# Self attention's queries, keys and values made inside its steps, in small rings, in a one-core decoder kernel

## The chip, the cores and the metric

One core of one Trainium2 chip. The metric is the device time of the whole program in microseconds; several executions are taken and the median stands. All arithmetic is float32.

## The reference, cut to what matters

A decoder layer on x of shape (32, 64, 256): 32 sequences of 64 tokens, 2048 tokens in all.

```python
# 1. self attention, 16 heads of 16, alibi bias, soft cap, causal
q, k, v = split(x @ Wq.T + bq), split(x @ Wk.T + bk), split(x @ Wv.T + bv)
scores = 30.0 * tanh((q @ k.T + slopes * rel) / sqrt(16) / 30.0)
probs = softmax(where(causal, scores, -inf))
x = layernorm(x + (probs @ v) @ Wo.T + bo)
# 2. cross attention to ctx_512 (32, 64, 64) as keys and values, 32 query heads, 8 key heads of 8, no projections
x = layernorm(x + softmax(qh @ kh.T / sqrt(8)) @ vh)
# 3. mixture of 64 experts, top 6, and a shared one
x = layernorm(x + routed(x) + shared(x))
```

## The kernel before

The 2048 tokens are 16 tiles of 128 rows (two sequences each). Each engine has a program of its own, written out by hand, and the engines meet at semaphores; an engine runs its instructions in program order. Stages: self attention (a loop over the tiles), cross attention with the routing and most of the shared expert (a second loop), the tables of the routed blocks, the loop over blocks of 128 routed rows with the experts' weights in a ring of four slots (`wring`), and the final sums and norm.

**Self attention.** `self_step(i)` runs on TensorE, ScalarE and VectorE for i from -3. In step i TensorE multiplies probabilities and values of tile i (L740), makes one 512-column piece of a key or query projection (`qk_chunk`, L697, bank 2), transposes the context of tile i (L755), makes the values of one tile (`v_tile`, L703, bank 3), multiplies by Wo (L772) and makes the scores of tile i+2 (`scores_of`, L729). VectorE adds the bias to the scores of tile i+1 (L1071), divides the context of tile i (L1083, L1085), masks tile i+1 (L1091), and does the residual and norm statistics (L1095 to L1105); ScalarE does tanh and exp (L552, L555), moves the context (L560), and moves the projections out of PSUM (`qk_in`, L527 and L532; `v_in`, L539). GpSimd does the Newton steps of the norm. Every four tiles VectorE adds the output bias to the input rows (`with_bias`, L1064).

The projections of the first four tiles are made ahead of the steps, in all eight banks (`qk_chunk(0, m, m)`, `v_tile(j, 4 + j)`); those of the other twelve in the steps -3 to 8. Steps 9 to 15 have none. Keys lie whole in `reg_qk`, values of all tiles in `reg_v`, and queries, spread over the heads by a mask (`qdiag`), in two buffers of 512 tokens. `reg_v` is cleared by VectorE at the start (L1022).

**Cross attention.** Its keys are loaded by DMA into one of two buffers `xkeys`, 16 small transfers a tile, issued by SyncE (`key_tile`, L346); a tile's load waits until the scores of the tile two before it are made. The zeros around the keys are set once: GpSimd clears the first buffer, in `wring`, at its step 8 (L471), when the context values have been read out of it, and VectorE the second one, in `reg_qk`, at step 14 (L1109). On ScalarE's queue four large transfers zero the accumulators in HBM (`zero_rows`, L628). After the last scores SyncE loads the weights of the first four experts into `wring` (`weights`, L368 and L369):

```python
            sp.wait_ge(xs_mm, KC * NT)
            for e in range(WS):
                weights(e, e)
            set_rows(2)
```

and the blocks' loop begins when the tables are made.

## Time and profile before

| | us |
|---|---|
| median of 3 runs | 766.16 (761.43 to 774.07) |
| the profiled execution | 767.37 |
| its span, first to last instruction | 765.6 |
| mean granted clock of TensorE | 0.951 of full |
| busy in the span: TensorE, VectorE, GpSimd, ScalarE | 689.2, 505.9, 387.5, 288.2 |

The page of the profile gives averages over the whole span; the change touches the first 330 us, so the stages must be read one by one, and in each of them the order of the instructions on every engine. Numbers of lines are those of the kernel before.

### The profile page before, as it was taken

How to read it: one execution, taken by the hardware profiler on the slowest of the kernel's cores; microseconds unless marked ns; L12 is line 12 of the kernel's file. 1: busy time of each engine (PE TensorE's matmuls, PEld its weight loads, DVE VectorE, ACT ScalarE, POOL GpSimd, SP SyncE). 2: the span in 40 equal slices, each digit the busy share in tenths (PEclk: the TensorE clock that was granted, in tenths of full speed). 3: DMA queues.
4: the chain of work that ended last, by engine and by line, in shares of the span. 5: the costliest groups of instructions: out<-in, count | busy, mean ns of one | idle time of the engine just before them, and what ended most of it. 6: DMA issues, size and time to landing. Idle time of an engine off the chain costs nothing.

```text
span 765.6 us, 17442 instructions
## 1 busy us (share of the span) xinstructions
PE 689.2 (90%) x4568; PEld 453.6 (59%) x4569; DVE 505.9 (66%) x1645; ACT 288.2 (38%) x584; POOL 387.5 (51%) x509
## 2 busy tenths in 40 slices
PE   6999877589899999987899999999999999999674
PEld 3555544256656657654667666666766766666421
DVE  6577765569998887746466666666666666666436
ACT  3767723145566665631122222222222222222102
POOL 3045432213677677675156656655656555555320
PEclk9999975689999999999899999999999999999998
DMA  8533330031552532523389888988898898988784
GB/s 236 168 118 119 117 125 0 15 104 37 172 178 88 190 104 102 179 94 125 95 199 223 188 213 196 217 215 199 213 216 200 210 213 189 210 191 160 201 250 160
DMA packets 96714, 123.01 MB, mean 161 GB/s; under 512 B 11040, under 2 KB 76800, under 8 KB 96512
## 3 DMA queue, kind: packets, MB, share of 16 engines
q1 hardware_dynamic: 38608, 56.76, 21.8%
q0 software_dynamic: 23616, 30.69, 21.6%
q10 hardware_dynamic: 34416, 34.66, 17.1%
q8 instruction: 36, 0.59, 0.3%
q14 instruction: 38, 0.31, 0.1%
HBM read 71.33 MB, written 50.73 MB: 159 GB/s over the span
## 4 chain that ended last, share of the span: by engine, by line
PE 70%; DVE 10%; issue 6%; DMA 4%; ACT 4%; POOL 3%; SPq 2%; DVEq 1%; POOLq 0%; ACTq 0%
PE ps L955 19%; PE ps L974 14%; PE ps L965 6%; PE ps L831 4%; PE ps L945 4%; PE ps L840 3%; PE ps L800 3%; PE ps L820 3%; PE ps L697 3%; PE ps L772 2%; PE ps L809 2%; DVE prob L1071 2%; PE ps L729 2%; POOL rows_d L485 2%; DMA acc_d<-reg_q,toks 1%
## 5 line engine op out<-in xcount | busy, mean ns | idle before, releaser
L506 POOL DMA_INDIRECT acc_d<-reg_q,toks x132 | 206.6, 1565 | 168.1 <-DVE reg_q L1311 150.0
L955 PE MATMUL ps<-wring,reg_q 128*128 x528 | 181.0, 466 | 1.8 <-DVE reg_q L1281 1.8
L974 PE MATMUL ps<-wring,reg_q 88*128 x528 | 137.2, 382 | 0.6 <-ACT reg_q L661 0.6
L974 PEld LDWEIGHTS ps<-wring,reg_q 88*128 88x128 f32 x528 | 99.8, 191 | 37.9 <-issue 5.6
L485 POOL DMA_INDIRECT rows_d<-x_sb,slot x96 | 93.4, 973 | 38.2 <-issue 27.3
L955 PEld LDWEIGHTS ps<-wring,reg_q 128*128 128x128 f32 x528 | 91.2, 193 | 30.6 <-issue 3.0
L661 ACT ACTIVATE reg_q<-ps 88x256 f32<-88x256 f32 x132 | 50.0, 379 | 135.9 <-PE ps L965 114.0
L665 ACT ACTIVATE reg_q<-ps 128x176 f32<-128x176 f32 x132 | 41.9, 317 | 141.1 <-PE ps L955 141.1
L1281 DVE COPY reg_q<-ps 128x256 f32<-128x256 f32 x132 | 56.0, 425 | 49.8 <-PE ps L945 45.9
L1311 DVE TENSOR_SCALAR reg_q<-ps,wcol 128x256 f32<-128x256 f32 x132 | 63.9, 484 | 32.8 <-PE ps L974 32.7
L1291 DVE TENSOR_TENSOR reg_q<-reg_q,ps 128x176 f32<-128x176 f32 x132 | 44.6, 338 | 50.2 <-ACT reg_q L665 49.8
L105 POOL TENSOR_SCALAR ltmp<-lmv 128x1 f32<-128x1 f32 x32 | 8.7, 273 | 114.7 <-DVE lmv L1105 81.4
L965 PE MATMUL ps<-ident,reg_q 128*88 128x128 f32 x264 | 55.9, 294 | 7.0 <-issue 4.3
L965 PEld LDWEIGHTS ps<-ident,reg_q 128*88 128x88 f32 x264 | 22.0, 123 | 50.2 <-DVE reg_q L1291 45.2
L945 PE MATMUL ps<-ident,reg_q 128*128 128x128 f32 x264 | 50.8, 275 | 0.0
L831 PE MATMUL ps<-reg_v,wsgu_sb 128*128 128x512 f32 (+1 forms) x96 | 44.0, 602 | 0.8 <-DVE off L1187 0.8
L820 PEld LDWEIGHTS ps<-xval,prob 128*64 128x64 f32 x1024 | 33.2, 140 | 18.5 <-ACT prob L589 15.3
L583 ACT ACTIVATE reg_v<-reg_v 128x1024 f32<-128x1024 f32 x32 | 33.7, 1053 | 20.3 <-DVE reg_v L1122 20.1
L1120 DVE TENSOR_REDUCE xmax<-ps 128x16 f32<-128x1024 f32 x32 | 39.2, 1224 | 1.6 <-PE ps L800 1.4
L1122 DVE TENSOR_TENSOR reg_v<-ps,xmax 128x1024 f32<-128x1024 f32 x32 | 39.2, 1224 | 1.1
L820 PE MATMUL ps<-xval,prob 128*64 128x18 f32 x1024 | 36.4, 214 | 2.5 <-ACT prob L589 2.2
L108 POOL TENSOR_SCALAR ltmp<-lrs,ltmp 128x1 f32<-128x1 f32 x96 | 32.9, 343 | 9.7
(208 smaller groups left out, 1045.2 us busy)
## 6 DMA issues: line engine op xcount, KB each, us to landing
wring<-in_wgu SPq DMA_DIRECT2D x64, 352.0 KB
reg_q<-rows_d ACTq DMA_DIRECT2D x134, 136.0 KB, 3.1
wring<-in_wdn SPq DMA_DIRECT2D x64, 176.0 KB
rows_d<-pad ACTq DMA_DIRECT2D x4, 2176.0 KB, 8.7
acc_d<-pad ACTq DMA_DIRECT2D x4, 1664.0 KB, 7.5
reg_qk<-acc_d SPq DMA_DIRECT2D x8, 512.0 KB, 8.8
acc_d<-reg_q,toks POOLq DMA_INDIRECT x132, 4.7
xT_sb<-in_xT SPq DMA_DIRECT2D x4, 512.0 KB, 7.0
```

What stands on the lines that cost most here:

```text
L485: g.indirect_dma_start(out=rows_d[:, :], out_offset=bass.IndirectOffsetOnAxis(ap=slot[:, 8 * j + k:8 * j + k + 1], axis=0), in_=x_sb[:, j, ...
L506: g.indirect_dma_start(out=acc_d[:, :], out_offset=bass.IndirectOffsetOnAxis(ap=toks[:, q:q + 1], axis=0), in_=y_sb[:, q, :], in_offset=No ...
L661: a.activation(actT[0:FH, r, :], ps[0:FH, 4 + r, 0:2 * P], ACT.Copy).then_inc(b_actT, 1)
L820: last = mm(ps[b * S:(b + 1) * S, 6, (8 * c + n) * 18:(8 * c + n + 1) * 18], xpT[:, c, n * P + b * S:n * P + (b + 1) * S], xval[:, 2 * i + ...
L831: last = mm(ps[0:m, bank + u, :], wsgu_sb[:, k, u * SF + f0:u * SF + f0 + m], x2T[:, k, n * N512:(n + 1) * N512], start=(k == 0), stop=(k ...
L945: last = pe.transpose(ps[:, r, c * P:(c + 1) * P], xg[:, q, c * P:(c + 1) * P], ident[:])
L955: last = mm(ps[:, 2 + r, 0:2 * F], xgT[:, r, c * P:(c + 1) * P], wring[:, bass.ds(w_slot * W_SLOT + c * 2 * F, 2 * F)], start=(c == 0), st ...
L965: last = pe.transpose(ps[0:FH, 4 + r, c * P:(c + 1) * P], act[:, r, c * FH:(c + 1) * FH], ident[:])
L974: last = mm(ps[:, 6 + r, 0:D], actT[0:FH, r, c * P:(c + 1) * P], wring[0:FH, bass.ds(slots[0] * W_SLOT + WGU + c * D, D)], start=(c == 0), ...
L1281: v.tensor_copy(xgT[:, r, :], ps[:, r, 0:D]).then_inc(b_xgT, 1)
L1291: v.tensor_tensor(act[:, r, :], gate[:, r, :], ps[:, 2 + r, F:2 * F], ALU.mult).then_inc(b_act, 1)
L1311: v.tensor_scalar(y_sb[:, q, :], ps[:, 6 + r, 0:D], wcol[:, r:r + 1], None, ALU.mult).then_inc(b_y, 1)
```

## The change

- The keys of a pair of tiles (256 tokens) are made in the even steps, the first half of the queries' features in the odd steps, the second half of the queries' features and the values tile by tile beside them; the steps begin at -4 and the projections run to step 12. Nothing is made ahead of the steps. Keys and first queries pass through bank 2, values and second queries through bank 3.
- Keys and queries lie in rings of two pairs, values in a ring of four tiles (`v_sb`), of which only the ring is cleared.
- ScalarE moves keys, the first half of the queries, and values out of PSUM; the second half of the queries is moved by VectorE, by one instruction a pair, behind the score bias of the even steps.
- Both buffers of cross attention's keys lie in `reg_qk`, apart from the rings, and GpSimd clears them at the start. So tiles 0 and 1 of these keys are loaded at the start.
- The first four experts' weights are loaded between the key tiles 6 to 9.

```diff
+        kT = reg_qk[:, KC * T:KC * T + 2 * KC * PAIR].rearrange("p (r c t) -> p r c t", r=2, c=KC)
+        v_sb = reg_qk[:, KC * T + 2 * KC * PAIR:KC * T + 2 * KC * PAIR + VR * NVT].rearrange("p (i h b e) -> p i h b e", i=VR, h=H, b=2)
+        qdiag = reg_q[:, 0:NQ].rearrange("p (r c h t) -> p r c h t", r=2, c=KC, h=QH)
+        xkeys = [a[:, 0:XK].rearrange(...) for a in (reg_qk[:, 0:XK], reg_qk[:, XK:2 * XK])]
...
@@ SyncE
+            for i in range(2, NT):
+                key_tile(i, i % 2)
+                if i == 5:
+                    sp.wait_ge(xinit, 6)
+                if 6 <= i < 6 + WS:
+                    weights(i - 6, i - 6)
+                if i == 12:
+                    set_rows(0)
+            set_rows(1)
             set_rows(2)
@@ GpSimd
+            for i in range(2):
+                g.memset(xkeys[i].rearrange("p c h t -> p (c h t)"), 0.0).then_inc(xz[i], 1)
...
-                if i == 8:
-                    pool.wait_ge(xinit, 6)
-                    g.memset(wring[:, 0:XK], 0.0).then_inc(xz[0], 1)
@@ ScalarE
+            def keys_in(p):
+                sc.wait_ge(qk_mm, 2 * p + 1)
+                wait(sc, sc_mm, 2 * (p - 1))
+                for c in range(KC):
+                    a.activation(kT[:, p % 2, c, :], ps[:, 2, c * PAIR:(c + 1) * PAIR], ACT.Identity,
+                                 bias=bk_sb[:, c:c + 1]).then_inc(qk_ev, 1)
+            def queries_in(p):
+                sc.wait_ge(qk_mm, 2 * p + 2)
+                wait(sc, sc_mm, 2 * (p - 1))
+                for h in range(QH):
+                    a.activation(qdiag[:, p % 2, 0, h, :], ps[:, 2, 0:PAIR], ACT.Identity,
+                                 bias=bqh[:, 0, h:h + 1], scale=head[:, h:h + 1]).then_inc(qk_ev, 1)
+            def v_in(j):
+                sc.wait_ge(v_mm, j + 1)
+                wait(sc, pv_mm, j - VR + 1)
...
@@ TensorE
+            def keys_of(p):
+                if p % 2 == 0:
+                    pe.wait_ge(l_xT[p // 2], 16)
+                wait(pe, qk_ev, EV * p)
+                for c in range(KC):
+                    last = chunk(wk_sb, c, p, 2, c)
+                last.then_inc(qk_mm, 1)
+            def queries_of(p):
+                ...
+                pe.wait_ge(qk_ev, EV * p + EV_K)
+                chunk(wq_sb, 0, p, 2, 0).then_inc(qk_mm, 1)
+            def values_of(j):
+                ...
+                wait(pe, v_ev, 2 * j)
+                if j % 2 == 0:
+                    wait(pe, qk_dve, j // 2)
+                    chunk(wq_sb, 1, j // 2, 3, 1)
+                else:
+                    pe.wait_ge(qk_dve, j // 2 + 1)
+                (values of tile j into bank 3, columns 0 to 255)
@@ in TensorE's self_step
+                if there(i, 4) and i % 2 == 0:
+                    keys_of((i + 4) // 2)
+                if there(i, 3) and i % 2:
+                    queries_of((i + 3) // 2)
...
+                if there(i, 3):
+                    values_of(i + 3)
@@ VectorE
-            v.memset(reg_v[:], 0.0).then_inc(vinit, 1)
+            v.memset(v_sb.rearrange("p i h b e -> p (i h b e)"), 0.0).then_inc(vinit, 1)
...
@@ in VectorE's self_step, between the score bias and the division of the context
+                if there(i, 2) and i % 2 == 0:
+                    p = (i + 2) // 2
+                    ve.wait_ge(v_ev, 2 * (2 * p + 1))
+                    wait(ve, sc_mm, 2 * (p - 1))
+                    v.scalar_tensor_tensor(qdiag[:, p % 2, 1, :, :], ps[:, 3, PAIR:2 * PAIR].unsqueeze(1).to_broadcast([P, QH, PAIR]),
+                                           bq_sb[:, 1:2], head[:].unsqueeze(2).to_broadcast([P, QH, PAIR]),
+                                           ALU.add, ALU.mult).then_inc(qk_dve, 1)
...
-                if i == NT - 2:
-                    v.memset(reg_qk[:, 0:XK], 0.0).then_inc(xz[1], 1)
```

## Rows read from the trace of the kernel before

**Rows 1.** Stages: us, busy (x) by engine, PEclk, DMA share, GB/s.

```profile
25.00:97.00 72.00, 64.10 (x644) 39.43 (x640) 50.90 (x82) 52.65 (x82) 28.67 (x77) 1.00 0.36 121
...
97.00:145.00 48.00, 35.89 (x322) 21.97 (x318) 28.21 (x52) 12.77 (x17) 14.85 (x52) 0.61 0.16 53
...
170.00:217.00 47.00, 41.87 (x498) 30.05 (x494) 42.02 (x123) 25.16 (x45) 25.69 (x50) 0.91 0.30 98
```

**Rows 2.** Timeline, step 4; start us, us, engine, line, operation, tiles.

```profile
58.11 1.13 PE L740 MATMUL ps<-reg_v,prob 128*64 128x34 f32 x32
...
58.27 1.20 DVE L1071 TENSOR_TENSOR prob<-ps,bias 128x1024 f32<-128x1024 f32 x1
...
59.68 0.43 DVE L1085 TENSOR_TENSOR cbuf<-ps,crec 128x256 f32<-128x256 f32 x1
...
60.99 0.38 PE L755 MATMUL ps<-ident,cbuf 128*128 128x128 f32 x2
...
61.69 1.23 DVE L1091 TENSOR_TENSOR prob<-prob,mask 128x1024 f32<-128x1024 f32 x1 [1.59 <-ACT prob L555]
...
61.91 1.93 POOL L455 COPY xval<-wring 64x1024 f32<-64x1024 f32 x1 [0.56 <-POOL lrs L109]
...
62.83 1.16 DVE L1095 TENSOR_SCALAR x_sb<-res,lmv,lrs 128x256 f32<-128x256 f32 x1
...
64.20 1.13 PE L740 MATMUL ps<-reg_v,prob 128*64 128x34 f32 x32
```

**Rows 3.** Timeline: score biases that open steps 0, 9 and 14.

```profile
32.21 1.22 DVE L1071 TENSOR_TENSOR prob<-ps,bias 128x1024 f32<-128x1024 f32 x1
...
91.79 1.21 DVE L1071 TENSOR_TENSOR prob<-ps,bias 128x1024 f32<-128x1024 f32 x1
...
129.59 1.23 DVE L1071 TENSOR_TENSOR prob<-ps,bias 128x1024 f32<-128x1024 f32 x1 [0.79 <-PE ps L729]
```

**Rows 4.** Timeline of the start.

```profile
2.69 7.31 DVE L1022 MEMSET reg_v<- 128x8704 f32 x1 [2.56 <-issue]
...
6.25 6.23 PE L697 MATMUL ps<-xT_sb,wk_sb 128*128 128x512 f32 x8 [6.25 <-DMA xT_sb<-in_xT]
...
10.09 1.28 ACT L527 ACT_TABLE_LOAD   x1 [9.95 <-PE ps L697]
...
15.75 3.62 PE L703 MATMUL ps<-wv_sb,xT_sb 128*128 128x256 f32 x16
...
25.94 1.22 DVE L1071 TENSOR_TENSOR prob<-ps,bias 128x1024 f32<-128x1024 f32 x1 [3.75 <-PE ps L729]
```

**Rows 5.** Groups of ScalarE by line: busy us, mean ns of one, idle before.

```profile
L560 ACT ACTIVATE cbuf<-ps 128x256 f32<-128x256 f32 x16 | 6.1, 380 | 7.1 <-PE ps L755 6.8
```

**Rows 6.** Timeline, a VectorE instruction of the added kind.

```profile
369.07 0.42 DVE L1320 SCALAR_TENSOR_TENSOR reg_q<-ps,reg_q 128x256 f32<-128x256 f32 x1
```

**Rows 7.** Timeline, the end of self attention.

```profile
135.36 1.93 PE L740 MATMUL ps<-reg_v,prob 128*64 128x34 f32 x32
...
137.00 1.76 DVE L1109 MEMSET reg_qk<- 128x2048 f32 x1 [0.38 <-issue]
...
138.68 0.20 DVE L1083 RECIPROCAL crec<-ps 128x16 f32<-128x16 f32 x1
```

**Rows 8.** DMA issues by line: KB each, us to landing (median).

```profile
acc_d<-pad ACTq DMA_DIRECT2D x4, 1664.0 KB, 7.5
```

**Rows 9.** The chain that ended last: a key tile on its way.

```profile
165.68 2.66 DMA reg_qk<-in_ctxT
```

**Rows 10.** Timelines of cross attention: issues of ScalarE and SyncE, and the scores.

```profile
189.71 0.37 ACTq L628 DMA_DIRECT2D acc_d<-pad  x1
...
193.56 7.59 SPq L346 DMA_DIRECT2D reg_qk<-in_ctxT  x16
...
207.87 1.09 PE L800 MATMUL ps<-reg_qk,x1T 64*64 64x512 f32 x8 [0.51 <-issue]
```

**Rows 11.** Who waited for whom, SyncE's queue: us in total, times, longest.

```profile
SPq L379 <- DVEq L1252: 14.8, 1, 14.8
```

More of the change, by code:

```diff
@@ L147, in decoder @@
         reg_q = sb("reg_q", [P, NQ + 2 * KC * P])
-        qdiag = [a[:, 0:NQ].rearrange("p (c h t) -> p c h t", c=KC, h=QH) for a in (reg_qk, reg_q)]
+        qdiag = reg_q[:, 0:NQ].rearrange("p (r c h t) -> p r c h t", r=2, c=KC, h=QH)
         at = [0]
@@ L163, in decoder @@
         XK = KC * XHT * P
-        xkeys = [a[:, 0:XK].rearrange("p (c h t) -> p c h t", c=KC, h=XHT) for a in (wring, reg_qk)]
+        xkeys = [a[:, 0:XK].rearrange("p (c h t) -> p c h t", c=KC, h=XHT) for a in (reg_qk[:, 0:XK], reg_qk[:, XK:2 * XK])]
         prob = sb("prob", [P, 2, H * S])
@@ L369, in weights @@
                 sp.dma_start(w[0:FH, WGU:], wdn[bass.ds(e, 1), :, :].rearrange("e p n -> (e p) n")).then_inc(w_in[q], 16)
-            sp.wait_ge(xs_mm, KC * NT)
-            for e in range(WS):
-                weights(e, e)
+            for i in range(2, NT):
[7 more added lines that the diff above has]
+            set_rows(1)
             set_rows(2)
@@ L728, in scores_of @@
                             t = slice(b * S, (b + 1) * S)
-                            last = mm(ps[t, g, c * QH * S:(c + 1) * QH * S], kT[half, c, j * P + b * S:j * P + (b + 1) * S],
-                                      qdiag[n % 2][half, c, :, tok + b * S:tok + (b + 1) * S], start=True, stop=True)
+                            at_t = slice(tok + b * S, tok + (b + 1) * S)
+                            last = mm(ps[t, g, c * QH * S:(c + 1) * QH * S], kT[half, p % 2, c, at_t], qdiag[half, p % 2, c, :, at_t],
+                                      start=True, stop=True)
                 last.then_inc(sc_mm, 1)
@@ L741, in self_step @@
                                   prob[:, r, h * S:(h + 1) * S],
-                                  v_sb[:, i, h, :, :],
+                                  v_sb[:, i % VR, h, :, :],
                                   start=True, stop=True)
                     last.then_inc(pv_mm, 1)
-                n, m = divmod(i + 3 + GROUP, GROUP)
-                if n < T // N512:
-                    if m == 0:
-                        pe.wait_ge(l_xT[n], 16)
-                    pe.wait_ge(qk_ev, evicted(n, m))
-                    qk_chunk(n, m, 2)
+                if there(i, 4) and i % 2 == 0:
+                    keys_of((i + 4) // 2)
+                if there(i, 3) and i % 2:
+                    queries_of((i + 3) // 2)
+                if i == 0:
+                    pe.wait_ge(const, 3)
                 if there(i):
@@ L776, in self_step @@
                     scores_of(i + 2)
-            for i in range(-3, NT):
+            for i in range(-4, NT):
                 self_step(i, i % 2)
@@ L1035, in _ @@
             ve.sem_inc(heads, 1)
-            ve.wait_ge(qk_mm, 2)
-            v.tensor_scalar(kT[:, 1, 0:N512], ps[:, 1, :], bk_sb[:, 1:2], None, ALU.add).then_inc(qk_dve, 1)
-            ve.wait_ge(qk_mm, 2 * KC)
-            for h in range(QH):
-                v.tensor_scalar(qdiag[0][:, 1, h, :], ps[:, 2 * KC - 1, :], head[:, h:h + 1], bqh[:, 1, h:h + 1],
-                                ALU.mult, ALU.add).then_inc(qk_dve, 1)
             ve.wait_ge(iotas, 3)
```

78 lines of the change are left out of this document (23 added, 55 removed).

## The prediction

> **What bounds the kernel now.** I read the stages first [rows 1]. From 25 to 97 us (self attention's steps with projections) TensorE is busy 64.1 of 72 us at a granted clock of 1.00. From 97 to 145 us (the steps without) it is busy 35.9 of 48 us at 0.61, a mixture of the levels 1.2 and 2.4 GHz: many a matmul takes longer there, although there is less to do. Next the timeline of one full step [rows 2]. Two chains are nearly as long as each other. TensorE's runs from one product of probabilities and values to the next: 58.11 to 64.20, 6.09 us, with no hole worth naming. VectorE's runs from the score bias (58.27) over ScalarE's tanh and exp to the mask (61.69) and on to the norm of the tile before. Between bias and mask VectorE has only the two small context instructions and then idles 1.59 us: that hole is where the change puts its new instruction. In this step GpSimd copies context values (61.91, 1.93 us) and the VectorE instruction beside it takes 1.16 us, though it has only 256 columns. So the even steps 2 to 8, which have such a copy, are VectorE's; the others lie at about 6.1 us, plus the output bias of some 1.2 us where there is one. Last, the length of the steps by their opening biases [rows 3]: steps 0 to 8 take 91.79 - 32.21 = 59.58 us (6.62 each), steps 9 to 13 take 129.59 - 91.79 = 37.80 us (7.56 each). The steps with less work are the longer ones. After the tables nothing is touched.
>
> **The start.** Before, 16 records of 512 columns of keys and queries and 16 of 256 of values are made from 6.25 us on, and three more pieces and tiles in the first steps, so that the first bias stands at 25.94 [rows 4]. Now the first scores need the keys of one pair, its queries and one or two tiles of values. But the pieces go through two banks and wait for each other's evictions. I walk that chain twice. A record of 512 columns takes 6.23 / 8 = 0.78 us at first, one of 256 at full speed 3.62 / 16 = 0.226; a record of 256 at the slow rate is thus some 0.43. An eviction of 256 columns on ScalarE is 0.38 [rows 5]. Keys (8 records, slow) end at 9.7; ScalarE's first activation comes after its table load, 10.09 + 1.28 = 11.4, and two evictions end at 12.15. From here, at full speed: queries' first half 4 x 0.226 to 13.1; its four evictions to 14.8; second half and values of tile 0 on TensorE to 15.0; keys of pair 1 to 16.8; values of tile 0 out of PSUM at 15.8; VectorE's new instruction, 1.22, at 17.2; values of tile 1 to 18.3; scores 1.1; the first bias at 19.7. All at the slow rate it is: 13.9, 17.3, 20.7, 22.4, scores 2.0, first bias at 24.5. TensorE has holes of one to two and a half us in this chain, so I take neither end but the middle, 22.1: **-3.8 us**, with bounds -6.2 and -1.4. VectorE's clearing (7.31 us for 8704 columns) shrinks to 2176 columns, 1.8 us, and the head masks, which waited for it, are ready at about 7.3, ahead of need.
>
> **The projections' new place.** The work is the same, one tile a step. Steps 0 to 8 keep theirs: 59.58. Steps 9 to 12 now have projections. At full clock, as in step 4, they take 6.09 each, step 9 with its output bias (1024 columns on VectorE, as the score bias) 1.2 more: 25.6. Step 13 is the first light one; I give it 6.4. Sum 91.6 against 97.38. What the change adds to the loop:
> - 16 records of 256 columns a pair instead of 8 of 512: the same columns, with twice the weight loads, which run beside the matmuls. I give it 0.05 a step: 13 x 0.05 = 0.65.
> - The queries' second half on VectorE, once in two steps. A SCALAR_TENSOR_TENSOR out of PSUM takes 0.42 for 256 columns [rows 6], what a tensor_tensor takes; at 1024 columns the score bias takes 1.20 [rows 2], so I take 1.22. It stands behind the bias (done 59.47), so it ends at 60.7, and the context's two instructions at 61.45 instead of 60.11. The mask at 61.69 does not move. Behind it on VectorE are queued the context, which TensorE's transposes await: they start at 61.55, not 60.99, 0.57 late. Steps 2 to 8 have VectorE's chain as the longer one, so there 0 to 0.1 shows; steps 0, 10 and 12 pay 0.4 to 0.57. Sum 1.5; bounds 0 and 7 x 0.57 = 4.0. Its own wait, for ScalarE's eviction of the tile of the step before, is long fulfilled.
> - ScalarE evicts 4 x 0.38 less a pair, and is not the bound: 0.
> - Rings: the evictions wait for scores and products that ended in the step before: 0 in the steady loop.
>
> Gain 97.38 - (91.6 + 0.65 + 1.5) = **-3.6 us**, with bounds -5.8 (no cost) and -0.5 (all of 4.0, and step 13 at half speed).
>
> **The end of self attention.** VectorE's clearing of the second key buffer (137.00, 1.76 us) stands before the division of the last context, while TensorE had its product ready at 135.36 + 1.93 = 137.29; the division starts at 138.68 [rows 7]. It now starts at about 137.4: **-1.3 us**. GpSimd does both clearings at the start, some 1.8 each; it has nothing to wait for it until the first norm, in step 0: 0.
>
> **Cross attention.** The loads of key tiles 0 and 1 move to the start; tile 0 was there long before, tile 1 was not waited for. The others keep their places. Four times SyncE issues two weight transfers behind a key tile (8 issues of about 0.4 us), 528 KB each time. SyncE then waits for the next scores anyway. In the queue the next key tile lies behind them. Of the four that follow, key tile 7 stands beside a zeroing: 1664 KB land in 7.5 us, so 528 KB take about 2.4 [rows 8]; a key tile itself lands 2.7 us after its last issue [rows 9]. Its issues take 7.59 us from 193.56, the zeroing is issued at 189.71, and its scores start at 207.87 [rows 10]: it is 4 us early, and 2.4 fit. So 0, with bounds 0 and +2.4 for each of the four. The freed time at the end is no gain: SyncE stood 14.8 us waiting for the tables [rows 11] with the weights already issued. The same stage has no other term: steps 2 to 5 were at a granted clock of 0.91, and I leave them there.
>
> Sum: -3.8 - 3.6 - 1.3 = -8.7. The profiled execution took 767.37 (span 765.6 and 1.8 around it, unchanged): 758.7. The median of the runs stands 1.2 below it, so by that it would be 757.5. I say **759**: the loop's term has more room above than below.
>
> **The rivals.** *The clock stays up.* In its stead of three light steps only (13 to 15) the array may never drop before cross attention. For: it dropped only after the projections ended. Against: the light steps before are at 0.61 from 97 us on, and the first of them began at 91.79 [rows 1, 3]. At full clock the last product takes 1.13 and not 1.93 [rows 2, 7]; with the transposes, Wo's two products, the scores and the first of cross attention this makes 5 us: 754.
> *VectorE becomes the bound.* The new instruction's 1.22 shows in all seven even steps, because the context's delay is passed on each time: 7 x 1.22 = 8.5 for 1.5: 766, no gain. For: VectorE is busy 50.9 of 72 us, and gets 0.6 more a step. Against: the hole of 1.59 us.
> *Key tiles come late: slower than before.* If the weights' transfer shares the DMA engines with the zeroing, 528 KB take twice 2.4 and more, and the key tiles 7 to 10 each come some 2.8 us after they are wanted. It decides from the point at which such a tile lands more than 4 us later than now. 4 x 2.8 = 11: 770. The Trainium skill (DMA: Bandwidth & Descriptors, Queues, rings and completion order) states that a DMA engine takes turns between the queues that have work, packet by packet, which is how the zeroing on ScalarE's queue would stretch the weights on SyncE's.
> *The clock falls inside the full steps.* Smaller pieces with a wait between each may count as a pause. For: in 170 to 217 us TensorE is busy 41.9 of 47 us, the same share as in the full steps, and the clock is 0.91. Against: the full steps already have holes of the size that is added, at 1.00 [rows 1]. TensorE's 6.09 us of a step, half of it at half speed, are 3 us more; in each of the seven even steps: 21, 780. The Trainium skill (TensorE: Matmul & The Clock Gate, A second HAM failure mode: psum-queue depth-cycling) has this as a rule: cycling through PSUM with short idles between groups of matmuls lets the clock swing between its levels. By that rule the time would be the 780 of this case; the full steps before, which cycle two banks in the same way at 1.00 [rows 1], do not bear it out.
>
> **How the numbers follow.** Forecast 759 (755 to 764): 0.52. Clock up, 754: 0.14. VectorE the bound, 766: 0.15. Key tiles late, 770: 0.08. Clock falling, 780: 0.05; the rest, 0.06, is spread by the scatter of the runs, 761 to 774 for one kernel. A change under 2% (15 us) can hardly be told from none here. Range 751 to 768: it holds the first three, and not the last two. Faster by over 2% (under 751): 0.10, from the low end of the clock's case; slower by over 2%: 0.04; within 2%: 0.86.
>
> **What would show it.** First score bias at 22 us (20 to 24.5). Steps 9 to 12 at 6.1 to 6.7 us and granted clock 1.00 to about 110 us; the even steps' transposes half a us later behind the context. The new VectorE instruction at 1.22, x8. No VectorE clearing at the end, the division right behind the last product. Scores of key tiles 7 to 10 with no wait for a DMA. It is wrong if the first bias stands above 24.5, if the even full steps exceed 7 us, if a DMA row stands before the cross scores, or if the expert stage moves.

## The result, and the profile after

| us | before | changed |
|---|---|---|
| median of 20 runs each | 766.29 (761.43 to 775.64) | 758.24 (751.94 to 767.50) |
| ratio of the times | | 0.988, 95% interval 0.985 to 0.990 |
| the profiled execution; its span | 767.37; 765.6 | 754.79; 753.0 |
| mean granted clock of the profiled execution | 0.951 | 0.962 |

The change makes the kernel 1.2% faster, 8 us by the medians, against 759 forecast. The runs of the changed kernel fall in two bunches, nine from 751.94 to 754.79 us (mean granted clock 0.962 to 0.977), to which the profiled execution belongs, and eleven from 758.22 to 767.50 (0.951 to 0.965). So the 12.6 us between the two spans hold some luck, and the parts of them are worth more than the sum.

| stretch | before | changed | difference | forecast |
|---|---|---|---|---|
| start to the first score bias | 25.94 | 21.54 | -4.40 | -3.8 |
| to the next bias (step -1) | 6.27 | 6.35 | +0.08 | 0 |
| steps 0 to 8 | 59.58 | 59.76 | +0.18 | in the next row |
| steps 9 to 13 | 37.80 | 32.10 | -5.70 | -3.6 for steps 0 to 13 |
| step 14 to the first cross scores | 14.03 | 12.68 | -1.35 | -1.3 |
| first to last cross scores | 168.97 | 168.59 | -0.38 | 0 |
| to the first expert matmul | 56.45 | 55.78 | -0.67 | 0 |
| to the end | 396.6 | 396.2 | -0.4 | 0 |

The stages first, for the same stretches as [rows 1]; columns as there.

```profile
25.00:97.00 72.00, 66.05 (x717) 48.32 (x716) 59.49 (x92) 47.70 (x87) 28.48 (x83) 1.00 0.38 122
97.00:145.00 48.00, 34.77 (x324) 21.57 (x324) 31.61 (x54) 20.23 (x34) 13.76 (x50) 0.80 0.16 50
170.00:217.00 47.00, 43.10 (x456) 28.54 (x448) 41.36 (x120) 26.79 (x47) 33.32 (x60) 0.89 0.59 190
```

The clock of the second row rose from 0.61 to 0.80, though this stretch now reaches further behind self attention's steps than before. From 100 to 120 us alone it is 1.00: steps 9 to 12, which now have projections, no longer run at half clock, nor does step 13. The timeline of step 4 beside [rows 2], then the biases that open steps 0, 9 and 14 beside [rows 3]:

```profile
53.99 1.13 PE L757 MATMUL ps<-reg_qk,prob 128*64 128x34 f32 x32
54.15 1.20 DVE L1078 TENSOR_TENSOR prob<-ps,bias 128x1024 f32<-128x1024 f32 x1
55.28 1.27 DVE L1085 SCALAR_TENSOR_TENSOR reg_q<-ps,bq_sb,head 128x1024 f32<-128x1024 f32 x1
...
56.75 0.43 DVE L1099 TENSOR_TENSOR cbuf<-ps,crec 128x256 f32<-128x256 f32 x1
57.23 0.44 PE L772 MATMUL ps<-ident,cbuf 128*128 128x128 f32 x2 [0.18 <-DVE cbuf L1099]
57.39 1.06 POOL L456 COPY xval<-wring 64x1024 f32<-64x1024 f32 x1 [0.17 <-POOL lrs L109]
57.57 1.95 DVE L1105 TENSOR_TENSOR prob<-prob,mask 128x1024 f32<-128x1024 f32 x1 [0.40 <-ACT prob L559]
...
60.35 1.13 PE L757 MATMUL ps<-reg_qk,prob 128*64 128x34 f32 x32
```

```profile
27.89 1.22 DVE L1078 TENSOR_TENSOR prob<-ps,bias 128x1024 f32<-128x1024 f32 x1
...
87.65 1.21 DVE L1078 TENSOR_TENSOR prob<-ps,bias 128x1024 f32<-128x1024 f32 x1
...
119.75 1.20 DVE L1078 TENSOR_TENSOR prob<-ps,bias 128x1024 f32<-128x1024 f32 x1
```

The new instruction fills the hole: VectorE's idle time ahead of the mask is 0.40 us, and was 1.59. The mask still starts 3.4 us behind the bias, as before. In this step, what GpSimd's copy takes from VectorE has only moved, from the small instruction behind the mask (1.16 us where it takes 0.41 alone) to the mask (1.95 where it takes 1.23 alone). The step is 6.75 us long, and was 6.78.

The start, beside [rows 4]:

```profile
6.40 3.67 PE L698 MATMUL ps<-xT_sb,wk_sb 128*128 128x256 f32 x8 [6.40 <-DMA xT_sb<-in_xT]
...
10.17 1.28 ACT L526 ACT_TABLE_LOAD   x1 [10.04 <-PE ps L698]
...
12.45 2.96 PE L698 MATMUL ps<-xT_sb,wq_sb 128*128 128x256 f32 x8 [2.38 <-ACT reg_qk L526]
13.74 1.93 ACT L534 ACTIVATE reg_q<-ps,bqh,head 128x256 f32<-128x256 f32 x4 [1.43 <-PE ps L698]
...
16.80 1.89 PE L698 MATMUL ps<-xT_sb,wk_sb 128*128 128x256 f32 x8
17.92 1.28 DVE L1085 SCALAR_TENSOR_TENSOR reg_q<-ps,bq_sb,head 128x1024 f32<-128x1024 f32 x1 [3.63 <-ACT reg_qk L543]
...
21.54 1.23 DVE L1078 TENSOR_TENSOR prob<-ps,bias 128x1024 f32<-128x1024 f32 x1 [2.34 <-PE ps L746]
```

The chain is the one that the prediction walked: keys, table load, eviction, queries, second half, scores. TensorE's 2.38 us of waiting for ScalarE's eviction is its largest hole. The end of self attention and the first cross scores, beside [rows 7]:

```profile
123.46 2.07 PE L786 MATMUL ps<-wo_sb,cbuf 128*128 128x256 f32 x4 [1.39 <-ACT cbuf L564]
...
125.46 1.93 PE L757 MATMUL ps<-reg_qk,prob 128*64 128x34 f32 x32
...
127.44 0.26 DVE L1097 RECIPROCAL crec<-ps 128x16 f32<-128x16 f32 x1 [0.71 <-PE ps L757]
...
132.43 3.69 PE L814 MATMUL ps<-reg_qk,x1T 64*64 64x512 f32 x16 [0.56 <-ACT x1T L618]
```

The division stands right behind the last product. But from 123 us on each matmul takes its half-clock time (1.93 for 32 records that take 1.13 at full clock), into cross attention. This stretch is what the change did not fix, and the experiments take it up. In cross attention, beside [rows 10, 11], the first early weights, the loads of key tile 7 (issued from 180.15), the two halves of tile 6's scores (184.10 and 191.97) and the first half of tile 7's (196.28):

```profile
176.29 0.36 SPq L361 DMA_DIRECT2D wring<-in_wgu  x1
176.30 0.42 ACTq L630 DMA_DIRECT2D acc_d<-pad  x1
...
180.15 8.82 SPq L346 DMA_DIRECT2D reg_qk<-in_ctxT  x16
184.10 1.99 PE L814 MATMUL ps<-reg_qk,x1T 64*64 64x512 f32 x8 [0.51 <-issue]
...
191.97 1.99 PE L814 MATMUL ps<-reg_qk,x1T 64*64 64x512 f32 x8
...
196.28 1.09 PE L814 MATMUL ps<-reg_qk,x1T 64*64 64x512 f32 x8
```

```profile
SPq L378 <- DVEq L1264: 14.2, 1, 14.2
```

The weights are issued in the same instant as a zeroing, which is the case that the prediction feared, and no scores wait for a DMA behind them. Scores that wait for a key tile there are all the same, those of tile 3, ahead of any weights. They are in the kernel before as well (first line before, second line changed):

```profile
168.38 1.98 PE L800 MATMUL ps<-reg_qk,x1T 64*64 64x512 f32 x8 [3.17 <-DMA reg_qk<-in_ctxT]
156.65 1.09 PE L814 MATMUL ps<-reg_qk,x1T 64*64 64x512 f32 x8 [1.51 <-DMA reg_qk<-in_ctxT]
```

Tile 6 of the changed kernel met a fall of the clock, 0.50 from 184 to 192 us. Its two halves stand 7.87 us apart, where the halves of tile 5 stand 4.28 apart.

### The profile page after: what moved, and what is told of

Same layout as the page of the kernel before. It is cut to its first block, busy times and chain, and to the rows that moved or that the text cites. A ratio compares the mean times of both kernels' runs of the same rounds, so it can differ in the third digit from the quotient of the medians.

```text
span 753.0 us, 17627 instructions
## 1 busy us (share of the span) xinstructions
PE 679.8 (90%) x4632; PEld 460.6 (61%) x4633; DVE 505.9 (67%) x1647; ACT 286.2 (38%) x597; POOL 389.7 (52%) x510
## 4 chain that ended last, share of the span: by engine, by line
PE 73%; DVE 11%; issue 5%; DMA 4%; ACT 3%; SPq 2%; DVEq 1%; POOL 0%; POOLq 0%; ACTq 0%
PE ps L969 20%; PE ps L988 14%; PE ps L979 6%; PE ps L845 4%; PE ps L814 4%; PE ps L959 4%; PE ps L834 3%; PE ps L854 3%; PE ps L823 3%; PE ps L698 3%; PE ps L786 2%; PE ps L729 2%; DMA reg_v<-acc_d 2%; DMA acc_d<-reg_q,toks 1%; PE ps L746 1%
## 5 line engine op out<-in xcount | busy, mean ns | idle before, releaser
L814 PE MATMUL ps<-reg_qk,x1T 64*64 64x512 f32 x256 | 39.9, 700 | 10.3 <-ACT x1T L618 4.1
```

What stands on the lines that cost most here:

```text
L814: last = mm(ps[t, 2 * c + g, :], x1T[half, r, c, t], xkeys[r][half, c, :, t], start=True, stop=True)
```

## The experiments

All times of steps are distances between score biases in the profile, since whole runs of one kernel scatter by 2%. One thing has to be known to read the start: in most runs of the changed kernel and its variants TensorE is once at half clock there behind its first records, either in its first queries (step 0 then takes 6.4 us) or in step 0 (which then takes 7.9). This is read from the durations of its matmuls. The first bias alone moves by up to 1.5 us with that. The first matmul waits for the input's DMA and starts at 5.88 to 7.13 us in these profiles (6.40 in the changed kernel). Where the start is compared, it is by the third bias: 38.43 us before, 34.30 in the changed kernel.

**Is it the clock that made the light steps long?** The kernel before, with work added:

```diff
+                if 9 <= i <= 12:
+                    pe.wait_ge(qk_ev, evicted(3, 4))
+                    for k in range(KC):
+                        mm(ps[:, 2, :], wk_sb[:, k, 0:P], xT_sb[:, k, 0:N512], ...)
...
+                if 9 <= i <= 12:
+                    pe.wait_ge(v_ev, 2 * NT)
+                    for k in range(KC):
+                        mm(ps[:, 3, 0:D], xT_sb[:, k, 0:P], wv_sb[:, k, :], ...)
```

> The kernel before, with spare matmuls in steps 9 to 12 whose results nobody reads: one more 512-column key piece (4 matmuls) into bank 2 behind the products with the values, and one more values tile (4 matmuls) behind the transposes. Nothing else is changed. In the kernel before, the five steps from the bias at 91.79 to the one at 129.59 took 37.80 us, with a granted clock that fell behind 97 us. Theory A (the light steps are long because of the clock, and work that fills TensorE keeps it up, which is what the new split does for steps 9 to 12): although each of steps 9 to 12 now has some 1.3 us more of matmuls, the five steps take 32 to 33.5 us, the granted clock from 97 to 120 us is near 1.00, and the whole kernel is 4 to 5 us faster than before, near 761 us. Theory B (the light steps are long for another reason, such as the values or the exchange by the shared banks, and the new split gained by taking work out of the early steps): the five steps stay at 37 us or take up to 5 us more, and the kernel is the same or some us slower.

Measured: 759.56 us, 0.993 of the kernel before (0.990 to 0.997). The biases that open steps 9, 10, 11 and 14, and the stages:

```profile
91.51 1.21 DVE L1079 TENSOR_TENSOR prob<-ps,bias 128x1024 f32<-128x1024 f32 x1
98.94 1.22 DVE L1079 TENSOR_TENSOR prob<-ps,bias 128x1024 f32<-128x1024 f32 x1
104.96 1.21 DVE L1079 TENSOR_TENSOR prob<-ps,bias 128x1024 f32<-128x1024 f32 x1
...
124.77 1.22 DVE L1079 TENSOR_TENSOR prob<-ps,bias 128x1024 f32<-128x1024 f32 x1 [0.79 <-PE ps L729]
```

```profile
97.00:122.00 25.00, 21.76 (x235) 13.74 (x228) 18.10 (x33) 9.54 (x12) 9.67 (x32) 0.96 0.29 95
```

Steps 10 to 12 take 6.02 us each, with more work in them than the 7.2 to 7.8 us of before. The five steps take 33.26 us against 37.80. Theory A holds: matmuls that nobody reads make the kernel faster, and theory B's longer steps did not come. By themselves they give 4.5 of the 5.7 us that the change gained in steps 9 to 13. The clock then fell in step 13 (7.77 us).

**And how much is left in the clock behind step 12?** The changed kernel, with work in the last steps:

```diff
+                if i >= 13:
+                    chunk(wk_sb, 0, 7, 2, 0)
...
+                if i >= 13:
+                    chunk(wk_sb, 1, 7, 2, 1)
...
@@ cross attention
+                if i == -1:
+                    for spare in range(4):
+                        chunk(wk_sb, 0, 7, 4, 0)
```

> The changed kernel with spare matmuls whose results nobody reads: in steps 13 to 15 one 256-column piece (4 matmuls) into bank 2 ahead of the transposes and one ahead of the output projection, and four such pieces into bank 4 between self attention and cross attention. Nothing else is changed. In the changed kernel the output projection took 2.07 us instead of 1.13 from 123 us on, and the first cross scores 3.69 us for 16 matmuls at 132 us: TensorE was at half clock from about 122 to 148 us. Theory A (the clock falls because TensorE has too little to do in the last three steps, which the change doesn't fill): the output projections stay at 1.1 us to the end of self attention, the first cross scores take about 1.9 us, and the kernel is 3 to 5 us faster than the changed one, near 754 us. Theory B (the clock falls anyway, at the wait between the two attentions or whatever TensorE does): the spare work costs 1 to 3 us, near 760 us.

Measured: 748.56 us (745.96 to 750.62), 0.979 of before (0.974 to 0.984).

```profile
122.00:148.00 26.00, 22.03 (x216) 14.52 (x214) 16.31 (x25) 10.16 (x14) 5.38 (x20) 1.00 0.14 42
```

```profile
128.14 1.03 PE L790 MATMUL ps<-wo_sb,cbuf 128*128 128x256 f32 x4
...
129.95 1.95 PE L818 MATMUL ps<-reg_qk,x1T 64*64 64x512 f32 x16 [0.56 <-ACT x1T L618]
```

The granted clock from 122 to 148 us is 1.00, where the changed kernel had 0.61 in that stretch. From the last bias to the first cross scores it takes 9.72 us against 12.68, and cross attention's scores 164.92 against 168.59. Theory A holds. Its 3 to 5 us were too few by the medians, which differ by 9.7, but not all of that is shown to be the spare work's. The 3.0 us of the tail are: it takes 9.72 us in all three kernels of the new split with this spare work, and 12.25 us or more in those without it but for one (9.59, below). For most of the 3.7 us of cross attention it is not shown. Three variants below without spare work (queries on ScalarE, the late clearing, the bank of its own) took 165.2, 165.4 and 165.7 us there, without the fall of the clock in tile 6 that the changed kernel's profile has. The four runs lie within 5 us, where the twenty of the changed kernel spread over 16.

**Can the clock do it without the new split?** The kernel before, with the spare matmuls of the first experiment in steps 9 to 15, and those between the two attentions:

> The kernel before, with the spare matmuls (results nobody reads) not in steps 9 to 12 alone but in steps 9 to 15, and four small ones between the two attentions. It asks how much of the change's gain the clock can give without the new split. Theory A (the clock's share lies in the light steps and the tail, the split's own share in the start alone): the six intervals from the bias addition at 91.8 us on take 6.0 us each, the tail is 3 us shorter, the kernel is faster than the changed one, near 751 us, and behind the changed kernel with its own spare matmuls (748.6 us) by the start's 4 us less what the full steps differ. Theory B (the spare work beside the old split's large pieces holds up the last steps): 758 us or more.

Measured: 756.72 us, 0.987 (0.979 to 0.995). The last intervals are 6.04, 6.01, 6.03 and 6.02 us, the tail 11.82 against 14.03, and cross attention's scores 166.9. Theory A's steps are right and its 751 us is not: the time can't be told from the changed kernel's 758.24 (0.988), and is 8 us behind the changed kernel with spare matmuls. That is itself a result: unread matmuls in the old split give about what the whole change gives. Between these two profiles (spans 753.8 and 744.2) 3.1 us lie ahead of the first bias, -0.8 in the steps, 2.1 in the tail, 2.0 in cross attention and 3.2 behind the first expert matmul, where no edit reaches. So the split's own share that can be seen is the start and the clearing of [rows 7], which stands in this kernel's tail; the other parts scatter with the clock.

**What does VectorE's new instruction cost?** Twice, once taken away and once doubled. First the queries' second half on ScalarE:

```diff
+                if there(i, 2) and i % 2 == 0:
+                    p = (i + 2) // 2
+                    sc.wait_ge(v_ev, 2 * (2 * p + 1))
+                    wait(sc, sc_mm, 2 * (p - 1))
+                    for h in range(QH):
+                        a.activation(qdiag[:, p % 2, 1, h, :], ps[:, 3, PAIR:2 * PAIR], ACT.Identity,
+                                     bias=bqh[:, 1, h:h + 1], scale=head[:, h:h + 1]).then_inc(qk_dve, 1)
...
-                    v.scalar_tensor_tensor(qdiag[:, p % 2, 1, :, :], ...)
```

> The changed kernel, where the second half of a pair's queries is evicted by ScalarE (4 activations, at the head of an even step ahead of the tanh) instead of by VectorE's instruction of 1.28 us. Theory A, by the prediction's point that this instruction lies in a hole of VectorE in steps 2 to 8 and costs about half a us in steps 10 and 12: steps 2 to 8 keep their lengths, the even steps 10 and 12 get 0.1 to 0.5 us shorter if ScalarE has room for its 1.9 us more, and the kernel is within 2 us of 758. Theory B (VectorE sets the steps, and its instruction costs its whole 1.28 us in each even step): the six even steps are each about 1.2 us shorter, and the kernel 7 us faster. Theory C (ScalarE has no room): the even steps are up to 1.9 us longer, the kernel up to 10 us slower.

Measured: 755.6 us, 0.983 (0.979 to 0.988). Steps 2, 4, 6 and 8 take 6.54, 6.83, 6.61 and 6.85 us (changed kernel: 6.53, 6.75, 6.61, 6.85), step 10 6.03 (6.36), step 12 6.83 (6.36). The whole is 2.6 us under the changed kernel's median, where theory A had asked for 2 at most. In steps 2, 6 and 10 the edit is a clean test, and there theory A holds: in step 2 TensorE's transposes start 1.9 us behind the opening bias instead of 3.1, the context is delivered 1.2 us sooner, and the step is not the quicker for it; step 10 gains 0.33. In steps 4, 8 and 12 ScalarE's four activations (1.93 us) stand ahead of the tanh, and the mask starts 4.2 us behind the bias instead of 3.4:

```profile
58.45 1.22 DVE L1105 TENSOR_TENSOR prob<-prob,mask 128x1024 f32<-128x1024 f32 x1 [2.40 <-ACT prob L566]
```

In step 12 this makes the step longer, as theory C has it. In steps 4 and 8 the later mask misses GpSimd's copy and takes 1.22 and 1.24 us instead of 1.95 and 2.04, so that two effects cancel, and their unchanged lengths say nothing of VectorE's instruction.

Then twice:

```diff
+                    v.scalar_tensor_tensor(qdiag[:, p % 2, 1, :, :], ...).then_inc(spare_dve, 1)
+                    ve.wait_ge(spare_dve, p + 1)
                     v.scalar_tensor_tensor(qdiag[:, p % 2, 1, :, :], ...).then_inc(qk_dve, 1)
```

> The changed kernel, where VectorE evicts the second half of a pair's queries twice in each even step (the same instruction of 1.28 us once more, with the same result). Steps are counted by VectorE's bias additions. Theory A, by the prediction (in steps 2 to 8 the instruction lies in a hole of VectorE, which has about 0.4 us left there; in steps 0, 10 and 12 there is none left): steps 2, 4, 6 and 8 get 0.6 to 1.0 us longer, 0, 10 and 12 1.2 us, together 6 to 8 us, and the kernel is near 765 us. Theory B (VectorE has room, and what sets the step is TensorE): under 2 us in all.

Measured: 774.07 us (773.57 to 776.90), 1.011 of before (1.004 to 1.019), and 16 us over the changed kernel. Steps 2, 4 and 8 are longer by 1.16, 0.92 and 0.83 us, near the 0.6 to 1.0 of theory A. They now take 7.69, 7.67 and 7.68, all the same, which is 1.3 more than the 6.36 of the changed kernel's steps 10 and 12, where no copy of GpSimd stretches the mask. But steps 6, 10 and 12 are longer by 2.69, 2.95 and 2.98, far more than theory A's 0.6 to 1.0 for step 6 and 1.2 for the others, step 0 by 1.45 and step 13, which has no such instruction, by 1.10. The timeline of step 6 shows why:

```profile
74.75 1.28 DVE L1089 SCALAR_TENSOR_TENSOR reg_q<-ps,bq_sb,head 128x1024 f32<-128x1024 f32 x1
...
76.71 0.44 PE L772 MATMUL ps<-ident,cbuf 128*128 128x128 f32 x2 [2.62 <-DVE cbuf L1103]
76.98 1.57 PE L729 MATMUL ps<-wv_sb,xT_sb 128*128 128x256 f32 x4
78.34 1.91 PE L786 MATMUL ps<-wo_sb,cbuf 128*128 128x256 f32 x4
```

TensorE waits 2.62 us for the context, and then its matmuls take half-clock times (1.91 for four that take 1.03). The changed kernel waits 1.31 us at the same place and stays at full clock. Whether the rest of the 2.7 to 3.0 us is this was tried with a spare chunk in the wait:

```diff
+                if i >= 0 and i % 2 == 0 and i <= 12:
+                    chunk(wk_sb, 0, 0, 5, 0)
                 if there(i):
                     pe.wait_ge(ctx_n, i + 1)
```

> The kernel with VectorE's query eviction done twice, with one spare chunk of 256 columns (4 matmuls, some 1.0 us, results nobody reads) ahead of the transposes of each even step, where TensorE waited 1.5 to 2.6 us for VectorE's context. In the kernel without the spare chunk steps 2, 4 and 8 were 0.8 to 1.2 us longer than in the changed kernel, and steps 6, 10 and 12 2.7 to 3.0 us, with matmuls at half clock behind the wait. Theory A (the doubled instruction itself costs some 1 us a step, the rest is the clock, which falls because TensorE waits, and the spare chunk fills the wait): steps 6, 10 and 12 take 7.3 to 8.0 us instead of 9.3, and steps 2, 4 and 8 stay within 0.2 us; the kernel is near 769 instead of 774 us. Theory B (VectorE's chain alone makes the long steps): they stay at 9.3 us, the kernel at 774 us or more.

```profile
80.03 0.44 PE L774 MATMUL ps<-ident,cbuf 128*128 128x128 f32 x2 [1.76 <-DVE cbuf L1105]
80.30 1.03 PE L729 MATMUL ps<-wv_sb,xT_sb 128*128 128x256 f32 x4
81.17 1.03 PE L788 MATMUL ps<-wo_sb,cbuf 128*128 128x256 f32 x4
```

Steps 6 and 10 take 7.69 and 7.68 us instead of 9.30 and 9.31, step 12 8.03 instead of 9.34, and steps 2, 4 and 8 stay at 7.68, 7.67 and 7.67. The transposes come no sooner behind their bias; only the matmuls behind them are at full speed again. Theory A holds by these steps, step 12 at the edge of its range. Step 0 took 8.78 us, 0.92 more than without the spare chunk, and this stays open. The whole time tells nothing: four runs scatter from 759.98 to 780.73 us, and the profiled one took 765.02.

**Do the early weights cost anything?**

```diff
-                if i == 5:
-                    sp.wait_ge(xinit, 6)
-                if 6 <= i < 6 + WS:
-                    weights(i - 6, i - 6)
...
+            sp.wait_ge(xs_mm, KC * NT)
+            for e in range(WS):
+                weights(e, e)
```

> The changed kernel, with the first four experts' weights loaded behind the last cross scores again, as in the kernel before, instead of during cross attention. Theory A, by the prediction (the early load costs and gives nothing): last cross scores and first expert matmul as in the changed kernel, within 1 us (301.0 and 356.8 us), kernel the same, 758 us. Theory B (the early load collides with the key tiles and the tables, and costs 1 to 3 us in cross attention between 176 and 217 us): the last cross scores come 1 to 3 us sooner, near 299 us, and the kernel is faster by that. Theory C (the early load is worth something at the start of the experts): the first expert matmul comes over 1 us later than 356.8 us.

Measured: 754.89 us, 0.985 (0.980 to 0.990), which overlaps the changed kernel's interval. First to last cross scores 167.68 us against 168.59, from there to the first expert matmul 55.76 against 55.78. The two points themselves, 302.05 and 357.81, come 1.0 us later than asked, but step 13, which no edit touches and which ends before any weights were loaded in either kernel, took 7.90 us in this execution instead of 6.09. One profile against one can't settle 1 to 3 us here, as the same scores took 164.9 to 169.9 us in ten profiles with early weights. In the four with late ones, this one and three with the split of before, they took 165.7 to 169.0. The ranges cover each other, and so theory B's cost is not seen; a cost under 1 us can't be excluded. Nor is C's gain there.

**The clearing at the end of self attention**, put back on VectorE at step 14:

> The changed kernel, with the clearing of the second buffer of cross attention's keys back on VectorE in the last steps of self attention (1.76 us), as in the kernel before. Theory A, by the prediction: the last context division waits behind it, and the first cross scores start 1.3 us later after the last bias addition than the 12.68 us of the changed kernel. Theory B (the division wasn't what ended the tail): within 0.3 us of 12.68.

```profile
127.32 1.93 PE L756 MATMUL ps<-reg_qk,prob 128*64 128x34 f32 x32
...
128.96 1.76 DVE L1122 MEMSET reg_qk<- 128x2048 f32 x1 [0.38 <-issue]
130.65 0.20 DVE L1096 RECIPROCAL crec<-ps 128x16 f32<-128x16 f32 x1
```

The tail takes 14.03 us, 1.35 over the changed kernel's 12.68: theory A. (The whole, 756.72 us, can't tell 1.3 us.)

**The start.** A small activation ahead of ScalarE's waits loads the table at 0.8 us:

> The changed kernel, with one more small activation ahead of the waits of ScalarE at the start, so that its table is loaded before the first queries are there instead of behind them (its result is overwritten before it is read). Theory A (the 1.28 us of the table load lie on the path to the first bias addition): this addition comes at 20.3 us instead of 21.5, and the kernel is 1.3 us faster. Theory B (the products of the start wait for data, not for ScalarE): no change of over 0.3 us.

Measured: 754.45 us, 0.987 (0.982 to 0.991). The third bias comes at 33.81, 0.49 sooner and not 1.3: the queries' matmuls start at 11.31 instead of 12.45, but then take 3.75 us for eight instead of 2.96, at half clock to the end. Between the theories. In this run TensorE kept its clock to the end of self attention, with no spare work: its last product took 1.13 us and the tail 9.59. TensorE's waits in step 14 were the same to a hundredth of a us (0.92 and 1.39) as in the changed kernel's profile, where the clock fell behind them. Whether the fall comes there is not settled by the kernel alone.

The first query half in a bank of its own:

```diff
-                pe.wait_ge(qk_ev, EV * p + EV_K)
-                chunk(wq_sb, 0, p, 2, 0).then_inc(qk_mm, 1)
+                if p:
+                    pe.wait_ge(qk_ev, EV * p + EV_K)
+                chunk(wq_sb, 0, p, 2 if p else 4, 0).then_inc(qk_mm, 1)
...
@@ ScalarE's activations in queries_in: ps[:, 2 if p else 4, 0:PAIR] for ps[:, 2, 0:PAIR]
```

> The changed kernel, where the first pair's first query half goes to a bank of its own (4) instead of bank 2, so that it doesn't wait for ScalarE's eviction of the first half of the keys. Nothing else is changed. The wait there was 2.38 us of TensorE idle, behind which TensorE ran at a granted clock of 0.91 for the stage. Theory A (this wait is on the path of the start): the first bias addition at 19.5 us instead of 21.5 us, the kernel 2 us faster. Theory B (ScalarE's later evictions set the first bias addition anyway, so the wait only moves): 21 us or later, kernel the same.

Measured: 753.06 us, 0.981 (0.972 to 0.991). The first bias is at 18.69, but step 0 takes 7.90; by the third bias (32.94) it is 1.36 sooner. Theory A, at two thirds of its size.

All three edits together (spare matmuls at the end, table, bank):

> The changed kernel with three of the edits tried one by one before: the spare matmuls in steps 13 to 15 and between the two attentions (results nobody reads), ScalarE's table loaded ahead of its waits, and the first query half in a bank of its own. Counted to the third bias addition, where the three were seen to differ from the changed kernel's 34.30 us by +0.5 (which is noise of the start), -0.5 and -1.4 us: 32.4 us is expected. With the clock kept up at the end of self attention (-3.0 us in the tail, -3.7 us in cross attention, against the changed kernel's profile), the last cross scores at 292.5 to 293.5 us and the kernel at 746 to 747 us, faster than both kernels. Theory B (the edits of the start cover each other): no better than the spare matmuls alone, 748.6 us.

Measured: 746.14 us (745.01 to 747.72), **0.974 of before (0.970 to 0.979)**, 12 us under the changed kernel by the medians. By the two profiles it is 9.8: 3.6 at the third bias (0.4 of it an earlier first matmul), 3.0 in the tail, 3.7 in cross attention, of which the same holds as above, and 0.5 lost behind it. The third bias is at 30.70, sooner than asked, as neither the start nor step 0 (6.40) shows the second slow stretch; the last cross scores are at 290.74. With two more spare chunks in step -1:

> The kernel of the three edits, with two more spare chunks of 256 columns (4 matmul passes each, results nobody reads) into bank 5 behind the scores of the second tile, where TensorE waited 1.9 us for the first masked probabilities. Step 0 took 7.9 us in four runs and 6.4 in the others, and in the others it was the start that ran at half clock: TensorE is at half clock for about 3.5 us once in the start. Theory A (that stretch comes from TensorE's idle time of 1.9 and 2.4 us in the start, and the spare work fills it): step 0 takes 6.4 us, the third bias addition comes 1.5 us sooner than in the kernel of the three edits, and the whole is 1.5 us faster. Theory B (the stretch moves to another place, or the spare work holds up the products with the values): step 0 stays at 7.9 us, or is 0.5 to 1 us longer.

Measured: 749.0 us, 0.979 (0.973 to 0.985). The 1.5 us did not come: the third bias is at 31.36, 0.66 later than without the chunks (the first matmul started 1.02 later here, at 6.99, so 0.36 may be a gain), and the whole is 2.9 us slower by the medians. Step 0 takes 6.41 us, but it does so without the chunks too, so this doesn't say whether they helped. The clock fell in another place, step 12 (7.98 us instead of 6.36):

```profile
107.47 0.69 PE L777 MATMUL ps<-ident,cbuf 128*128 128x128 f32 x2 [2.11 <-DVE cbuf L1112]
107.95 1.91 PE L732 MATMUL ps<-wv_sb,xT_sb 128*128 128x256 f32 x4
```

That step's wait of 2.11 us is in the changed kernel as well, which kept its clock there. Step 12 is the first even step without a pair's keys, so TensorE has nothing to do between the product and the transposes.

## Why the prediction came out near, step by step

**The start, -3.8 forecast, -4.40 measured.** The chain was right and its middle value 0.6 too late. One duration in it was taken from the wrong row: the four evictions of the queries, costed at 0.38 us each by [rows 5], took 1.93 together, 0.48 each. Only part of the waits was foreseen to cost; the bank experiment shows that one of them, between keys and queries, is worth 1.4.

**The loop, -3.6 forecast, -5.5 measured.** That the light steps were long by the clock is shown: filling them with unread matmuls shortens them as the change does. Steps 0 to 13 were forecast at 91.6 + 0.65 + 1.5 = 93.75 us and took 91.86. What failed is the step on the costs, 2.15: steps 0 to 12 show 0.6 of them (0.18 in steps 0 to 8, 0.45 in 9 to 12), 1.5 less than forecast. Another 0.3 is step 13, put at 6.4, which took 6.09. Of the 0.05 a step for the smaller pieces nothing shows (steps 3 and 7 take 6.09 before and after). For the new instruction the prediction had the transposes 0.57 late and let steps 0, 10 and 12 pay nearly all of it. In step 4 they are 0.36 later behind the bias than before (3.08 us, was 2.72), and 1.2 later than in step 11, which has no such instruction (1.89). But the steps pay 0.19 in step 0 and 0.27 each in steps 10 and 12 (6.36 where step 11 takes 6.09); by the experiment that takes the instruction away, step 10 pays 0.33.

Two chains lead to the next bias. One runs over tanh, exp and mask, which the instruction does not move; in steps 2, 4, 6 and 8 GpSimd's copy stretches it, it is the longer one, and the delay is absorbed. The other runs over the context, the transposes and Wo's product to the residual, and it carries the delay. In steps 0, 10 and 12 it ends last, by little: VectorE waits 0.37 us for that product in step 10 and does not wait for it in step 11.

```profile
100.19 0.42 DVE L1115 TENSOR_TENSOR res<-ps,x_sb 128x256 f32<-128x256 f32 x1 [0.37 <-DVE x_sb L1109]
```

(The wait is put down to VectorE's norm, which was done at 99.83; Wo's product ended at 100.10.) The doubled instruction makes this chain 1.28 longer, 7.64, which is what steps 2, 4 and 8 then took. The 759 was picked above 757.5 because the loop's term had more room above than below; it came out near its low end.

**The end of self attention, -1.3 forecast, -1.35 measured**, and shown by the experiment that undoes it. **Cross attention, 0 forecast, -0.4 measured**, and no cost of the weights is seen. The 0 has luck in it, as either profile holds one fall of the clock in this stage (scores of 1.98 us at tile 3 in the kernel before, of 1.99 at tile 6 in the changed one, where 1.09 is the full-clock time). The prediction's sign "a DMA row stands before the cross scores" was met, at tile 3, but in the kernel before too, so it could not tell right from wrong. The Trainium skill (DMA: Bandwidth & Descriptors, Queues, rings and completion order) has a DMA engine take turns between queues; no run here shows the turns themselves. Weights and zeroing did start together at 176.3 us. Between 180 and 184 us the queues moved 394 GB/s and SyncE's 16 issues for key tile 7 took 8.82 us, yet that tile's scores, at 196.28, waited for no transfer: it was issued in full by 188.97, 7.3 us ahead of them. With the 2.7 us that a key tile takes to land [rows 9] this leaves 4.6 us, an estimate, beside the 4 of the prediction.

**The sum.** -8.7 forecast; by the medians it is -8.05, by the profiled spans -12.6. Of the 3.9 us between forecast and profile 0.6 are the start, 1.9 the loop, and 1.4 the rest, 1.1 of them behind the last cross scores, where no edit of the change reaches but that of the weights. The forecast of the median was thus helped by luck: the profiled execution of the changed kernel lies 3.5 us under its median, and costs that were put in without being there happen to stand where the other executions lose time to the clock.

**The rivals.** *The clock stays up* was priced at 5 us and is the real reserve: with spare work the tail is 3.0 us shorter, and the way on to the scores of tile 3 is 1.9 shorter (22.27 us, was 24.22), though the variant with the queries on ScalarE took 22.80 there without spare work. The change by itself brings it in some executions and not in others: in the profiled one the clock falls in step 14, and in the one with the early table, which has the same steps, it does not. *VectorE the bound* is one instruction away: at 2 x 1.28 the kernel is slower than before (1.011). *Key tiles late* did not happen. *The clock falls inside the full steps* didn't happen either in the changed kernel (1.00 from 25 to 97 us), but its mechanism exists: the doubled instruction set it off, and it then cost 1.3 to 1.6 us a step, which a spare chunk in the wait gave back. The Trainium skill (TensorE: Matmul & The Clock Gate, A second HAM failure mode: psum-queue depth-cycling) says that short idles between groups of matmuls let the clock swing; in these traces it is so in the steps with projections, and in step 12, behind waits of 2.1 and 2.6 us, in some of the steps that have them, and not behind 1.3; in step 14, which has less to do, the clock fell behind waits of 0.92 and 1.39 us.

## What to carry over

When a stretch with less work takes longer, look at the granted clock before anything else, and at the matmuls' durations for the same shape; spreading real work into it helps. Unread matmuls in the waits of TensorE helped as well, in the light steps, in the tail and beside the doubled instruction, but not in every place that was tried. Try them before a larger rewrite: here they gave about as much in the old split as the rewrite did. A delay of an engine matters only by what closes the step: find that wait first, and price an added instruction by how far it moves that one. An edit that takes an instruction off one engine puts it on another, so look there too before reading an unchanged step as "no cost". Compare parts of a profile, not whole times, where the clock makes whole times scatter by 2%, and look past a stretch that is slow in one run here and in the next there.

## What the runs showed of the hardware that was not expected

- A wait of TensorE of 2.62 us was followed by half clock in steps 6 and 10 of one execution and not in step 2 of the same, which had a wait of 2.63. Waits of 0.92 and 1.39 us in step 14 were followed by half clock in the changed kernel and not in the one with the early table. The length of the wait alone does not tell whether the clock falls.
- GpSimd's copy of 64x1024 stretches a VectorE instruction beside it: in the changed kernel the mask took 1.73 to 2.04 us in steps 2, 4, 6 and 8, which have the copy, and 1.22 or 1.23 in all other steps. Where the mask started 0.8 us later and missed the copy, it took 1.22 and 1.24 in steps 4 and 8 too. The Trainium skill (GPSIMD Engine Reference, Specifications) names contention of GpSimd with VectorE instructions that have two inputs in SBUF, as the mask has; the trace agrees.
- An activation of 256 columns out of PSUM takes 0.38 us as a copy and 0.48 us with a bias and a scale by partition, 0.42 with a bias alone:

```profile
64.31 0.38 ACT L564 ACTIVATE cbuf<-ps 128x256 f32<-128x256 f32 x1
...
64.59 1.93 ACT L534 ACTIVATE reg_q<-ps,bqh,head 128x256 f32<-128x256 f32 x4
...
71.95 0.83 ACT L526 ACTIVATE reg_qk<-ps,bk_sb 128x256 f32<-128x256 f32 x2
```
